# New order of work on TensorE, VectorE and ScalarE in every step of a vision layer

**Trace summary.** The page is one execution under the profiler, slowest core; times in us unless marked ns, Lnnn a source line. Parts: engine busy times, 40 slices in busy tenths (PEclk is TensorE's granted clock), DMA queues, the critical chain, the costliest instruction groups (busy, mean ns, idle before and its releaser), DMA issues.

```text
span 1135.8 us, 17713 instructions
## 1 busy us (share of the span) xinstructions
PE 1076.8 (95%) x6107; PEld 776.8 (68%) x6107; DVE 1037.1 (91%) x1888; ACT 972.2 (86%) x1567; POOL 246.5 (22%) x291
## 2 busy tenths in 40 slices
PE   8656999999999999999999999999999999999986
PEld 3343677777777777777777777777777777777664
DVE  3879999999999999999999999999999999999820
ACT  1377899999999999999999999999999999998752
POOL 3111222212122222121122221221222212210001
PEclk9678899999999999999999999999999999999998
DMA  9668779898899899998988899989888999772223
GB/s 205 133 121 156 120 138 171 171 184 156 152 169 169 156 165 173 185 165 159 163 160 161 158 174 178 171 158 159 162 162 162 170 172 175 121 122 38 38 38 38
DMA packets 177777, 168.31 MB, mean 148 GB/s; under 512 B 14353, under 2 KB 177743, under 8 KB 177743
## 3 DMA queue, kind: packets, MB, share of 16 engines
q1 hardware_dynamic: 123784, 117.65, 47.9%
q0 software_dynamic: 50048, 48.25, 32.7%
q10 hardware_dynamic: 3910, 1.97, 1.0%
HBM read 102.80 MB, written 80.76 MB: 162 GB/s over the span
## 4 chain that ended last, share of the span: by engine, by line
ACT 60%; PE 31%; DVE 6%; issue 2%; POOLq 0%; POOL 0%; DVEq 0%; ACTq 0%
PE bank L1216 12%; PE bank L1253 9%; ACT hidden L1034 7%; ACT normed L1060 5%; ACT normed L941 5%; ACT bonus L1006 3%; ACT L1034 3%; ACT L1138 3%; ACT decay L993 3%; ACT part_v_hi L928 3%; ACT den L949 3%; ACT decay L987 3%; ACT fresh L998 3%; ACT fresh L982 3%; ACT v_sb L977 3%; ACT normed_t L1085 2%
## 5 line engine op out<-in xcount | busy, mean ns | idle before, releaser
L1377 PE MATMUL bank<-w_sb,hidden 128*128 128x256 f32 x1024 | 238.9, 380 | 1.9 <-ACT hidden L1034 1.9
L444 POOL DMA_DIRECT2D out_dram<-moe x64 | 77.1, 1299 | 627.9 <-ACT moe L1045 627.1
L1377 PEld LDWEIGHTS bank<-w_sb,hidden 128*128 128x128 f32 x1024 | 184.6, 190 | 30.3 <-ACT hidden L1034 2.7
L1310 PE MATMUL bank<-w_o_t,den 128*128 128x256 f32 x512 | 122.5, 393 | 5.1 <-DVE den L668 4.7
L1310 PEld LDWEIGHTS bank<-w_o_t,den 128*128 128x128 f32 x512 | 96.8, 194 | 43.8 <-ACT hidden L968 15.1
L1324 PE MATMUL bank<-normed_hi,w_hi 128*128 128x512 f32 x256 | 110.7, 432 | 1.9 <-DVE normed_lo L661 1.9
L1253 PE MATMUL bank<-rows_in,conv_w 102*32 102x512 f32 x960 | 109.4, 595 | 0.7 <-DVE gap L627 0.7
L1324 PE MATMUL bank<-normed_lo,w_hi 128*128 128x512 f32 x256 | 101.6, 397 | 0.0
L1324 PE MATMUL bank<-normed_hi,w_lo 128*128 128x512 f32 x256 | 101.3, 396 | 0.0
L599 DVE SCALAR_TENSOR_TENSOR mixed_vr<-normed,params,normed_t 128x512 f32<-128x512 f32 x128 | 89.5, 740 | 0.0
L1034 ACT ACTIVATE hidden<-bank,b_full 128x512 f32<-128x512 f32 x128 | 81.0, 696 | 4.8 <-PE bank L1346 3.8
(11 more groups left out here) (163 smaller groups left out, 2683.7 us busy)
## 6 DMA issues: line engine op xcount, KB each, us to landing
rows_in<-gray_dram SPq DMA_DIRECT2D x180, 256.0 KB
planes<-in_x_dram SPq DMA_DIRECT2D x120, 256.0 KB, 8.2
gray_dram<-planes POOLq DMA_DIRECT2D x120, 256.0 KB, 5.9
out_dram<-resid SPq DMA_DIRECT2D x64, 256.0 KB, 4.8
out_dram<-moe POOLq DMA_DIRECT2D x64, 256.0 KB, 6.3
gray_dram<-in_x_dram SPq DMA_DIRECT2D x60, 256.0 KB, 4.4
rows_in<-gray_dram SPq DMA_DIRECT2D x120, 24.0 KB
rows_in<-in_x_dram SPq DMA_DIRECT2D x6, 256.0 KB
```

Of the source, the lines that this page charges most:

```text
L444: pool.dma_start(out_rows(at.j, at.u - FFN, half), moe[:, 2 * half:2 * half + 2, :], accum_op=ALU.add).then_inc(added[half], 16)
L1310: ins = pe.matmul(bank[BANK_WO[half]][:, i * D:(i + 1) * D], rwkv[:, 2 * kt + i, half * P:(half + 1) * P], w_t[3][:, kt, :], start=(kt == ...
L1377: pe.matmul(ps, hidden[:, m, i, rows], w2_sb[:, m, :], start=(m == 0), stop=False)
```

**Old kernel.**

| | before |
|---|---|
| median of the runs, us | 1137.72 |
| profiled execution, us | 1137.39 |
| its span, us | 1135.8 |
| TensorE busy | 1076.8 us (95%) |
| VectorE busy | 1037.1 us (91%) |
| ScalarE busy | 972.2 us (86%) |
| mean granted TensorE clock | 0.975 of full speed |

**Reference program.**

```python
edge = (|conv_x(gray)| + |conv_y(gray)|) / 2          # gray = weighted sum of 3 colors; 64 images of 256x256
n  = layernorm(edge);  s = n shifted by one row
k, v, r = (n*t + s*(1-t)) @ W.T                       # t, W: one each for k, v, r
p, p2 = running maxima over the rows
wkv = (e1*aa + e2*v) / (e1*bb + e2)                   # a recurrence over the 256 rows, per channel
h  = edge + (sigmoid(r) * wkv) @ Wo.T
xhat = layernorm(h);  top1 = argmax(xhat @ Wg.T)      # 8 experts
y  = sum over e of [top1 == e] * (gelu((xhat*s_e + b_e) @ W1_e + b1_e) @ W2_e + b2_e)
out = h + y
```

**Change tried.** No instruction is added or taken away. The three lists are put into a new order, and the waits are written anew for it. Some operations also move over a step's border: `first_layer(0)` now ends TensorE's step in which its pair is in PROJ, where before it came one step later in FFN; VectorE's `low_r` ends the step of EDGE; ScalarE's `log_denominator` moves from the end of a step to the start of the next. `transpose_route` (bf16) now stands between the convolution and the output projection instead of between two first-layer products. `gated_wkv`, on which the output projection waits, moves down VectorE's list. Core of the diff, the lists whole, and the waits that are named later:

```diff
# VectorE, step
 step(at):
+edge_sum(0, EDGE, at)
 edge_sum(1, EDGE, at)
-edge_sum(0, EDGE, at)
+residual(0, PROJ, at)
+edge_stats(EDGE, at)
 residual(1, PROJ, at)
-edge_stats(EDGE, at)
-residual(0, PROJ, at)
 aggregate(0, EDGE, at)
-low_r(WKV, at)
+resid_stats(PROJ, at)
 shift(0, EDGE, at)
 setup_projections(at)
-resid_stats(PROJ, at)
+den_scan(WKV, at)
 aggregate(1, PROJ, at)
-den_scan(WKV, at)
-shift(1, PROJ, at)
 denominator(WKV, at)
 fresh_values(WKV, at)
+shift(1, PROJ, at)
 bonus_values(WKV, at)
 num_scan(WKV, at)
 step_difference(EDGE, at)
 mix_k(EDGE, at)
 mix_v(EDGE, at)
+low_k(EDGE, at)
 numerator(WKV, at)
-low_k(EDGE, at)
 low_v(EDGE, at)
 normed2_low(0, PROJ, at)
+mix_r(EDGE, at)
+normed2_low(1, PROJ, at)
 gate_numerator(WKV, at)
 setup_rest(WKV, at)
 best_logit(PROJ, at)
 best_hits(PROJ, at)
+running_max(0, EDGE, at)
 rank_hits(PROJ, at)
-running_max(0, EDGE, at)
-mix_r(EDGE, at)
 gap_of(0, EDGE, at)
 first_hit(PROJ, at)
-gated_wkv(WKV, at)
 running_max(1, EDGE, at)
 route_of(PROJ, at)
 gap_of(1, EDGE, at)
-normed2_low(1, PROJ, at)
+gated_wkv(WKV, at)
+low_r(EDGE, at)
...
# ScalarE, step
 scaled(0, GRAY, at)
+scaled(1, GRAY, at)
 copy_logits(FFN, at)
-scaled(1, GRAY, at)
-copy_normed2_high(1, FFN, at)
+high_r(WKV, at)
+log_denominator(PROJ, at)
 reciprocal(PROJ, at)
-high_r(WKV, at)
+absolute(1, EDGE, at)
+copy_v(0, WKV, at)
+absolute(2, EDGE, at)
+fresh_arg(WKV, at)
+absolute(0, EDGE, at)
 absolute(3, EDGE, at)
-absolute(2, EDGE, at)
-absolute(1, EDGE, at)
-absolute(0, EDGE, at)
-copy_v(0, WKV, at)
+copy_route(FFN, at)
+fresh_of(WKV, at)
 bonus_of(WKV, at)
-fresh_arg(WKV, at)
 decay_arg(WKV, at)
 decay_of(WKV, at)
-fresh_of(WKV, at)
 reciprocal_std(0, EDGE, at)
-copy_route(FFN, at)
 normalise(EDGE, at)
 decay_rate(at)
+copy_v(1, WKV, at)
 reciprocal_std(1, PROJ, at)
+gelu(1, FFN, at)
+gelu(2, FFN, at)
+gelu(3, FFN, at)
 gelu(0, FFN, at)
-copy_v(1, WKV, at)
-gelu(2, FFN, at)
-gelu(1, FFN, at)
-gelu(3, FFN, at)
+copy_normed(0, EDGE, at)
+copy_normed(1, EDGE, at)
+gate_of(0, WKV, at)
 normalise2(PROJ, at)
-copy_normed(1, EDGE, at)
-copy_normed(0, EDGE, at)
 gate_of(1, WKV, at)
-gate_of(0, WKV, at)
 if at.has(WKV):
     act.preload_act_table_set("natural_log_exp_and_others")
-log_denominator(WKV, at)
 high_k(EDGE, at)
 copy_normed2(0, PROJ, at)
+copy_experts(0, FFN, at)
 high_v(EDGE, at)
+copy_normed2_high(1, PROJ, at)
 copy_normed2(1, PROJ, at)
-copy_experts(0, FFN, at)
 copy_normed2_high(0, PROJ, at)
 copy_experts(1, FFN, at)
...
# TensorE, step
 project_k(1, WKV, at)
+convolve(1, EDGE, at)
 convolve(2, EDGE, at)
 convolve(3, EDGE, at)
-convolve(1, EDGE, at)
 convolve(0, EDGE, at)
+transpose_route(FFN, at)
 experts_ready(at)
+output_projection(0, PROJ, at)
 output_projection(1, PROJ, at)
-output_projection(0, PROJ, at)
-first_layer(0, FFN, at)
-transpose_route(FFN, at)
+first_layer(1, FFN, at)
 first_layer(2, FFN, at)
-first_layer(1, FFN, at)
 project_v(1, WKV, at)
 mask_out(FFN, at)
 project_r(1, WKV, at)
...
 project_r(0, WKV, at)
 setup_experts(at)
 setup_projections(at)
+transpose_normed(0, EDGE, at)
 transpose_normed(1, EDGE, at)
-transpose_normed(0, EDGE, at)
 second_layer(0, FFN, at)
+transpose_normed2(0, PROJ, at)
 transpose_normed2(1, PROJ, at)
-transpose_normed2(0, PROJ, at)
 second_layer(1, FFN, at)
 route_logits(PROJ, at)
 project_k(0, EDGE, at)
+project_v(0, EDGE, at)
 transpose_logits(PROJ, at)
-project_v(0, EDGE, at)
+first_layer(0, PROJ, at)
...
# waits
 def den_scan:
-  wait(dve, s_fresh, at.count(stage, 1, 1))
+  wait(dve, s_decay, at.count(stage, 1, 1))
...
 def log_denominator:
-  wait(act, s_den, at.count(stage, 1, 1))
...
 def route_logits:
-  wait(pe, s_result[0], at.count(stage, 1, 1, back=1))
   wait(pe, s_normed2_t[1], at.count(stage, 1, 1))
...
 def output_projection:
   if half == 0:
-    wait(pe, s_normed2_lo[1], at.count(stage, 1, 1, back=1))
+    wait(pe, s_rwkv, at.count(stage, 1, 1))
   elif half == 1:
-    wait(pe, s_rwkv, at.count(stage, 1, 1))
+    wait(pe, s_route_t, at.count(stage, 1, 1, back=1))
     wait(pe, s_abs[2], at.count(stage, 1, 1, back=-2))
...
 def transpose_route:
-  wait(pe, s_resid[1], at.count(stage, 1, 1, back=-1))
+  wait(pe, s_route, at.count(stage, 1, 1))
+  wait(pe, s_abs[2], at.count(stage, 1, 1, back=-3))
...
```

More of the change, by code:

```diff
@@ L636, in edge_sum @@
                 elif half == 1:
-                    wait(dve, s_abs[2], at.count(stage, 1, 1))
+                    wait(dve, s_abs[3], at.count(stage, 1, 1))
                 hh = edge[at.buf(stage, 4)][:, 2 * half:2 * half + 2, :].rearrange("p i w -> p (i w)")
@@ L648, in residual @@
                 b = at.buf(stage, RESIDS)
-                if half == 1:
+                if half == 0:
                     wait(dve, stored[b], at.dma_count(stage, HALF, n=RESIDS, back=RESIDS))
@@ L658, in normed2_low @@
                     wait(dve, s_normed2_high[0], at.count(stage, 1, 1))
-                elif ct == 1:
-                    wait(dve, s_normed2_high[1], at.count(stage, 1, 1))
                 dve.tensor_tensor(normed2_lo[:, ct, :, :], pair_view(bank[BANK_NORMED2[ct]]),
@@ L672, in step_difference @@
                     return
-                wait(dve, s_normed_t[0], at.count(stage, 1, 1))
+                wait(dve, s_normed_t[1], at.count(stage, 1, 1))
                 dve.tensor_tensor(step_diff[:, :, :], normed_t[:, :, 1:T + 1], normed_t[:, :, 0:T],
@@ L717, in resid_stats @@
                     return
-                wait(dve, s_resid[0], at.count(stage, 1, 1))
+                wait(dve, s_resid[1], at.count(stage, 1, 1))
                 for b in range(NB):
@@ L725, in edge_stats @@
                     return
-                wait(dve, s_edge[0], at.count(stage, 1, 1))
+                wait(dve, s_edge[1], at.count(stage, 1, 1))
                 for b in range(NB):
@@ L963, in absolute @@
                     wait(act, s_edge_ps[1], at.count(stage, 1, 1))
-                elif n == 3:
-                    wait(act, s_edge_ps[3], at.count(stage, 1, 1))
+                elif n == 2:
+                    wait(act, s_edge_ps[2], at.count(stage, 1, 1))
                 half, c = divmod(n, 2)
@@ L981, in fresh_arg @@
                     return
+                wait(act, s_gap[1], at.count(stage, 1, 1))
                 act.activation(fresh[:, :, 1:T + 1], gap[:, :, :], ACT.Relu, scale=-1.0).then_inc(s_fresh_arg, 1)
@@ L997, in fresh_of @@
                     return
+                wait(act, s_fresh_arg, at.count(stage, 1, 1))
                 act.activation(fresh[:, :, 1:T + 1], fresh[:, :, 1:T + 1], ACT.Exp, scale=-1.0).then_inc(s_fresh, 1)
@@ L1002, in bonus_of @@
                     return
-                wait(act, s_gap[1], at.count(stage, 1, 1))
+                wait(act, s_rwkv, at.count(stage, 1, 1, back=1))
                 for ct in range(CH):
@@ L1029, in gelu @@
                     return
-                if m == 0:
+                if m == 1:
                     wait(act, s_masked, at.count(stage, 1, 1))
@@ L1074, in copy_normed2_high @@
                     return
+                if ct == 1:
+                    wait(act, s_normed2_ps[1], at.count(stage, 1, 1))
                 act.activation(normed2_hi[:, ct, :, :], pair_view(bank[BANK_NORMED2[ct]]), ACT.Copy
@@ L1246, in convolve @@
                     wait(pe, s_gap[0], at.count(stage, 1, 1, back=1))
-                elif n == 2:
+                elif n == 1:
                     wait(pe, rows_loaded[at.buf(stage)], at.dma_count(stage, X_DMAS))
@@ L1293, in project_r @@
                     return
-                if ct == 0:
-                    wait(pe, s_v[0], at.count(stage, 1, 1))
-                elif ct == 1:
+                if ct == 1:
+                    wait(pe, s_resid[1], at.count(stage, 1, 1, back=1))
                     wait(pe, s_low_r, at.count(stage, 1, 1))
@@ L1354, in transpose_normed2 @@
                 if ct == 0:
-                    wait(pe, s_gate[0], at.count(stage, 1, 1, back=-1))
-                elif ct == 1:
                     wait(pe, s_normed2, at.count(stage, 1, 1))
@@ L1362, in transpose_normed @@
                     return
-                if ct == 1:
+                if ct == 0:
+                    wait(pe, s_hidden[2], at.count(stage, 1, 1, back=3))
+                    wait(pe, s_normed, at.count(stage, 1, 1))
+                elif ct == 1:
                     wait(pe, s_hidden[3], at.count(stage, 1, 1, back=3))
-                    wait(pe, s_normed, at.count(stage, 1, 1))
                 transposed(normed, bank[BANK_NORMED[ct]], ct).then_inc(s_normed_ps[ct], 1)
@@ L1371, in second_layer @@
                 if half == 0:
-                    wait(pe, s_hidden[3], at.count(stage, 1, 1))
+                    wait(pe, s_hidden[0], at.count(stage, 1, 1))
+                elif half == 1:
+                    wait(pe, s_gate[1], at.count(stage, 1, 1, back=-2))
                 for i in range(2):
```

**Effect.** The edit cost 0.87% of the run time.

| | before | after |
|---|---|---|
| median, us | 1137.76 (4 runs, 1135.93 to 1137.81) | 1146.24 (4 runs, 1145.82 to 1148.22) |
| profiled span, us | 1135.8 | 1144.2 |
| one steady step, us | 32.28 | 32.66 |
| TensorE busy in 258.24 steady us | 257.13 | 252.68 |
| mean granted TensorE clock | 0.975 | 0.977 |

The kernel became slower: the ratio to the kernel before is 1.0087, 95% interval 1.0074 to 1.01.

What follows compares the result with a forecast made beforehand. The prediction took TensorE to bound the kernel; 0.14 us of idle time and 0.09 us of dearer starts gave 0.23 us a step, 7 us over 32 steps, 1130.5 us, discounted by about 1.5 us to 1132 us, range 1121 to 1146.

Steps and rivals of the forecast that it cites:

- the bf16 transposes of the route: Among TensorE's first-layer products: moving these transposes to the float32 ones removes one dearer product start, 0.09 us a step.
- the first term: TensorE's idle time, 0.14 us a step: mostly the logits' wait for the expert copy, which the new order drops.
- the prediction's first sentence: Steady state: TensorE bounds the kernel, busy for 257.13 of 258.24 us, VectorE for 253.23 and ScalarE for 242.51.
- The danger that was named: Output projection: its input stands behind about 4 us more VectorE work, while TensorE moves the projection back only about 1.7 us.
- The prediction's way to a slower kernel: Output projection waits 0.5 us every step; less the 0.23 us gained, 9 us more, 1146 us; chance of slower 0.22.

**Why the prediction was wrong.**

**What was right.** TensorE's products did become cheaper. It worked 257.13/258.24 of a 32.28 us step before, 32.14 us, and 252.68/258.24 of a 32.66 us step after, 31.96 us: 0.18 us less in each step. The prediction had 0.09 us of that, for the bf16 transposes of the route: they left the run of float32r products, and the product behind them no longer takes 0.32 us to the next start instead of 0.23. The rest it did not have: the logits' transpose, float32, still stands between float32r products, but adds 0.12 us there (513.14 to 513.72, less 0.46 for two products) where it added 0.21 us before.

**The step that failed** is the first term: TensorE's 0.14 us of idle time in a step was taken to be the logits' wait for the expert copy, and to go because the new list drops that wait. The named wait went, but the logits also need ScalarE's copy of the transposed input, and ScalarE brings it later: the idle time rose to 0.70 us (5.56 us in 7.91 steps), nearly all of it the logits' wait for that copy (0.69 us in a step). Behind this stands the prediction's first sentence, that TensorE bounds the kernel because it is busy for 257.13 of 258.24 us. It was busy, and yet a ring of TensorE and ScalarE was just as long as the step.

**The main cause.** A ring here is a chain of waits that passes through several engines and comes back to the same operation a step later. The step is one turn of such a ring: from the logits over TensorE's next products to ScalarE, and over ScalarE's list to the copy of the transposed input that the next logits wait for. Before, it passed from the convolution straight to ScalarE's first absolute value; after, that branch has 0.23 us to spare, and the longest one passes from the convolution through the output projection and VectorE's statistics to ScalarE's normalisation. The change made the turn 32.66 us instead of 32.28, and 28 such steps cost 10.6 us.

What the runs show is the part of one copy. The high copy of half 1 (`copy_normed2_high(1)`), made ahead of the logits' copy (`copy_normed2(1)`) and added to the kernel before as the only edit, lengthened its step by 0.50 us and the kernel to 1150.93 us. With the logits' copy put first again in the changed kernel, as the only edit, the step lost 0.25 of the 0.38 us (1141.59 us). Then a second ring was the longest, of VectorE and ScalarE alone, through the high part of k: 32.39 us in the chain of that run. When the high copy of half 0 also came ahead of that of half 1, and VectorE's numerator went into its wait for the high part of k, the step was 32.29 us, that of before within 0.01 us, and the kernel took 1132.85 us. The same two moves ended a wait of 0.2 us for a PSUM bank that k shares with the logits, so that the second ring held the remaining 0.13 us is read from the chain and not shown by a run of its own.

How the change's other moves share in the 0.38 us is reckoned from starts, not shown by runs: first-layer product 0 adds 1.48 us between the logits and the convolution, and the logarithm's move takes 0.96 us off ScalarE's part. What product 0 alone costs stays open. With it put back behind the output projection, as the only edit, the kernel took 1186.45 us, because a third ring, from VectorE's reading of the logits over k, the convolution and the rest of TensorE's list to ScalarE's high part of k and back, was then 33.79 us long; product 0 stands in it there with 1.40 us.

**The danger that was named did not come.** The prediction's way to a slower kernel was that the output projection would wait 0.5 us a step for the gated product, VectorE's result that it takes as input. The time given for it, 1146 us, is what was measured, but by luck: the projection has no idle time ahead of it, and the gated product ended 0.44 us before it began (1.26 us before the change).

**The drain**, which the prediction left out, gave 3.66 us back. Before, the last pair's first-layer product 0 stood behind a wait of 1.88 us, and its six matmuls ran at a granted clock of 0.50, the lower of the two levels (1.2 GHz), with 0.43 us between starts. In the new place, right behind the logits' transpose, they run at full clock, 0.23 us apart. From that transpose to first-layer product 1 the last pair takes 1.82 us (1122.23 to 1124.05) where it took 5.35 (1110.76 to 1116.11): 3.53 of the 3.66 us. The windows over just these matmuls, before and after:

```profile
1112.97:1115.70 2.73, 2.73 (x6) 1.82 (x7) 0.00 (x0) 0.00 (x0) 0.00 (x0) 0.50 0.58 80
...
1122.31:1123.84 1.53, 1.53 (x7) 1.03 (x7) 1.06 (x5) 0.00 (x0) 1.08 (x1) 1.00 0.00 0
```

The Trainium skill, Perfetto Trace Analysis, section "Identifying the Most-Contended Engine", says that the busy share of matmuls is not a good measure of how close TensorE is to its roofline (the most that it could do), because pipelined instructions look smaller in the trace. No run here measures that distance. The busy share misled here in a way of its own: at 99.6% TensorE was no more the bound than a ring that passed through it. The Trainium skill, Perfetto Trace Analysis, section "Optimization Strategy", says that a gap that returns again and again on the engine that should be full can mean that memory for the next tile is missing, for example too few buffers. Of two gaps here that fits the 0.87 us ahead of k in the kernel with product 0 put back, where k waits for a bank shared with the logits; the 0.69 us ahead of the logits came from an order, as moving one copy brought it to 0.21 us.

**What to carry to other kernels.**

When several engines are all above 93% busy, write down the rings before moving anything: for each wait that ends last, the legs through every engine and back to the same operation a step later. A ring as long as the step has no slack, however busy one engine looks. In the kernel before, a copy of 0.48 us put ahead of the ring's hand-over lengthened the step by 0.50 us; behind the hand-over, where it stood before, ScalarE had waits to spare (1.20 and 0.47 us in a step). A dropped wait gives nothing if the next input of the same operation comes no sooner. Expect a second ring just below the first (32.39 against 32.66 us here), which caps what mending the first one gives. And look where a moved product stands in the other rings: put back alone, it may lengthen one of them by more than it takes off the first.

**What the runs showed of the hardware that was not expected.**

What a change of kind costs depends on whether its data are ready: the logits' transpose (float32) between float32r products added 0.12 us in the kernel after, of which 0.03 us was the transpose's own time to the next start and 0.09 us the dearer start behind it. In the kernel before it added 0.21 us, where its weight load waited 0.3 us for ScalarE's copy of the logits. And the granted clock fell in the drain from one short stretch to the next: it was 0.98 of full speed in the 2.2 us up to 1112.9 us of the kernel before, in which TensorE was busy for 0.33 us, and 0.50 in the 2.73 us of six products from 1112.97 on.
